# TensorE's program with all 64 tiles of an image written out in place of loops of two tiles

**Profile.** The page is one execution under the profiler, slowest core; times in us unless marked ns, Lnnn a source line. Parts: engine busy times, 40 slices in busy tenths (PEclk is TensorE's granted clock), DMA queues, the critical chain, the costliest instruction groups (busy, mean ns, idle before and its releaser), DMA issues.

```text
span 30717.8 us, 1385445 instructions
## 1 busy us (share of the span) xinstructions
PE 26059.6 (85%) x615700; PEld 14515.8 (47%) x615700; DVE 25452.3 (83%) x14889; ACT 16799.3 (55%) x25555; POOL 22962.0 (75%) x9284
## 2 busy tenths in 40 slices
PE   7888878888888878888788887888978888788897
PEld 4445444444444444444444454444544454444454
DVE  7888778887788887888778888788887888778887
ACT  5555455554555545555455554555545555455554
POOL 6777767787677876778767877678867787677886
PEclk8887778887778877878778877788877888777887
DMA  3333433334333343443433334343343333433434
GB/s 78 88 87 86 88 83 88 88 88 91 82 87 88 87 92 82 91 89 86 87 86 88 88 88 85 87 92 88 86 88 88 87 89 88 84 88 86 89 88 85
DMA packets 1631138, 2677.22 MB, mean 87 GB/s; under 512 B 516736, under 2 KB 911504, under 8 KB 1485200
## 3 DMA queue, kind: packets, MB, share of 16 engines
q1 hardware_dynamic: 1625488, 2586.82, 38.4%
HBM read 1343.26 MB, written 167.77 MB: 49 GB/s over the span
## 4 chain that ended last, share of the span: by engine, by line
PE 47%; issue 18%; DVE 16%; SPq 6%; ACT 6%; DMA 3%; POOL 2%; DVEq 0%; ACTq 0%; POOLq 0%
PE pb L474 21%; PE py L487 10%; DVE big L852 8%; PE pre L436 6%; SPq L311 5%; DVE Bm L891 3%; PE py L495 2%; ACT big L656 2%; POOL big L1058 2%; PE pt L440 2%; PE pt L445 2%; DMA delta<-delta 2%; PE pre L428 2%; DVE delta L881 2%; PE pc L452 1%
## 5 line engine op out<-in xcount | busy, mean ns | idle before, releaser
L1058 POOL TENSOR_TENSOR big<-big,Cb 128x1024 f32<-128x1024 f32 x8192 | 21007.4, 2588 | 6154.6 <-DMA Cb<-c_scratch 3762.5
L852 DVE TENSOR_TENSOR_SCAN big<-big,pb 128x1024 f32<-128x1024 f32 x8192 | 18525.4, 2275 | 3561.6 <-PE pb L474 3498.2
L474 PE MATMUL pb<-Bm,duT 32*32 32x128 f32 x524288 | 11489.7, 312 | 2771.9 <-DVE big L852 1599.7
L656 ACT ACTIVATE big<-delta,A_s 128x508 f32<-128x508 f32 x16384 | 10534.2, 706 | 4676.3 <-DMA delta<-delta 4632.4
L474 PEld LDWEIGHTS pb<-Bm,duT 32*32 32x32 f32 x524288 | 8825.8, 118 | 7774.7 <-issue 7722.5
L487 PE MATMUL py<-big,sum_s 128*32 128x256 f32 x65536 | 5408.4, 457 | 169.4 <-POOL big L1058 148.4
L487 PEld LDWEIGHTS py<-big,sum_s 128*32 128x32 f32 x65536 | 1934.5, 124 | 3447.1 <-issue 2551.3
L428 PE MATMUL pre<-xw,conv_w 128*128 128x512 f32 x4096 | 2356.2, 658 | 108.1 <-DMA xw<-in_x_dram 92.8
L891 DVE TENSOR_TENSOR Bm<-pt,sum_s 128x2048 f32<-128x2048 f32 x1024 | 2315.9, 2262 | 84.5 <-PE pt L445 84.5
L689 ACT ACTIVATE tmp<-pre,chan_s 128x512 f32<-128x512 f32 x1024 | 701.9, 685 | 2450.8 <-PE pre L436 2450.6
L436 PE MATMUL pre<-u,dt_w 128*128 128x512 f32 x2048 | 1983.1, 1069 | 66.0 <-ACT delta L690 60.3
(11 more groups left out here) (92 smaller groups left out, 14056.7 us busy)
## 6 DMA issues: line engine op xcount, KB each, us to landing
delta<-delta SPq DMA_DIRECT2D x16384, 64.0 KB, 2.0
Cb<-c_scratch SPq DMA_DIRECT2D x4096, 256.0 KB, 6.8
xw<-in_x_dram SPq DMA_DIRECT2D x512, 128.0 KB, 5.8
acc_scratch<-ostage SPq DMA_DIRECT2D x512, 128.0 KB, 2.5
xw<-xT_scratch SPq DMA_DIRECT2D x512, 128.0 KB, 5.6
big<-acc_scratch SPq DMA_DIRECT2D x32, 2048.0 KB, 26.6
xin<-in_x_dram SPq DMA_DIRECT2D x256, 128.0 KB, 6.7
xT_scratch<-xout SPq DMA_DIRECT2D x256, 128.0 KB, 6.2
```

Source lines behind the costliest of these rows:

```text
L474: mm = pe.matmul(to[32 * c:32 * c + 32, :, STEP * k:STEP * k + STEP], duT[r:r + 32, d, k, 32 * h:32 * h + 32], Bm[r:r + 32, d, k, 4 * c:4 ...
L656: act.activation(decay[:, d, h, :, nh, 1:L], step, ACT.Exp, scale=A_s[:, o, h, nh:nh + 1]).then_inc(exp_done, 1)
L852: dve.tensor_tensor_scan(hid[:, unit % 8, :], a, pb[:, unit % 2].rearrange("p s t -> p (s t)"), 0.0, ALU.mult, ALU.add).then_inc(scan_done, 1)
L1058: pool.tensor_tensor(v, v, Cb[:, d, :, 2 * sp:2 * sp + 2, :].rearrange("p n s t -> p s n t"), ALU.mult).then_inc(mulc_done, 1)
```

**Starting point.**

- time, median of 3 runs: 30877.99 us (30868.01 to 30928.25)
- profiled execution: 30719.47 us, span 30717.8 us
- TensorE matmul busy: 26059.6 us, 85%
- VectorE busy: 25452.3 us, 83%
- GpSimd busy: 22962.0 us, 75%
- ScalarE busy: 16799.3 us, 55%
- instructions, all engines: 1385445, of which 615700 matmuls and 615700 weight loads
- instruction fetch (queue q8): 5385 packets, 88.23 MB
- chain that ended last: TensorE 47%, issue 18%, VectorE 16%

**Reference program.**

```python
def mamba(seq, p):
    xz = jnp.einsum('blc,ec->ble', seq, in_w)
    x, z = (xz[..., :di], xz[..., di:])
    x = silu(causal_conv(x, conv_w, conv_b))
    xdbl = jnp.einsum('bld,ed->ble', x, xp_w)
    dt, Bm, Cm = ...
    delta = jax.nn.softplus(jnp.einsum('blr,dr->bld', dt, dt_w) + dt_b)
    y = selective_scan(x, delta, -jnp.exp(A_log), Bm, Cm, Dp)   # h = exp(d*A)*h + d*u*B; y = h.C
    return jnp.einsum('bld,cd->blc', y * silu(z), out_w)

def run_bidir(seq, p):
    return 0.5 * (mamba(seq, p) + jnp.flip(mamba(jnp.flip(seq, 1), p), 1))

x_rec = 0.5 * (run_bidir(rows of x) + run_bidir(columns of x))
x = silu(group_norm(x_rec, 4 groups) * gn_w + gn_b) + x
x = x + einsum(box_mean_3x3(x), conv_w) + conv_b
```

**Patch.** TensorE's tiles go through a new helper: inside the loop over the images the body is emitted 64 times, with the tile's number a constant of the program, and there is no inner loop. The other four engines keep theirs. The range of `turns` (which tiles transpose a part of x) is written for tile numbers up to 28, the tiles that the first loop covers.

```diff
-                self.turns = 1 <= at <= 2
+                self.turns = 1 <= at <= 2 * LOOP
                 self.turned = self.turns or at == 2 * LOOP + 1
+
+        def unrolled(eng, start, body, flush):
+            with eng.Fori(0, B) as b:
+                start(b, b * PER_IMAGE)
+                for i in range(PER_IMAGE):
+                    body(b, Tile(b, i, i, i // 2))
+                flush(b, b * PER_IMAGE + PER_IMAGE)
+                yield b
...
-            for b in phases(pe, start, body, flush):
+            for b in unrolled(pe, start, body, flush):
```

**Forecast.** No engine was taken as full: TensorE and VectorE hand two PSUM buffers back and forth, so TensorE's stops stop VectorE. 224 stops x 2.7 us = 605 us off 30878 gives 30270 us, 8 times in 10 between 29900 and 30620.

**Outcome.** Change in run time: -2.8%.

The changed kernel takes 30036.62 us (30027.19 to 30121.94), the kernel before, run beside it, 30903.12 us (30868.01 to 30972.08): a ratio of 0.9723, with a 95% interval from 0.9697 to 0.9749. By the medians 866 us are saved.

A forecast was written before the change was run, and what follows sets the result against it.

The forecast's parts named there:

- the stop lies on the path: At each loop pass's opening, VectorE idles 5.14 us waiting for TensorE's first product, so the stop is not in slack.
- What a stop is: TensorE sits 2.6 to 4.2 us without visible reason before a pass's first product, which takes 1.96 us against 1.14.
- The size: Removing 28 stops per image, 224 in all, at 2.7 us each saves 605 us of 30878.
- the trial in the trace: In the kernel before, looped tile pairs take 112.98 and 112.12 us, written-out pairs 109.7: 2.4 to 3.3 us less.
- The deduction of 0.15 us for the other engines' loops: Gain per pair taken as 2.7 us, not 2.85, because the other engines' passes stay.
- The count of 224: Stops at TensorE's loop passes that the change removes: 28 per image, 224 in all.
- Instruction traffic: Should hardly move from 88.23 MB: at 64 bytes for each of 1385445 instructions, loops are already fetched anew every pass.
- The way to slower: Straight code starves for instructions, 2.6 us in each of 448 looped tiles: 582 us more, 31460 us; slower chance 0.08.
- The clock: Higher gains left open if TensorE's faster first products carry through the tile; no size given.

**Why the prediction was right, and where its sizes were off.**

The forecast was 30270 us, between 29900 and 30620, faster. Measured: 30036.62 us, inside the range; 866 us saved where 605 were forecast.

**The main cause** is TensorE's stop at each taken backward branch, while it waits for code. A pass of two tiles is about 4900 instructions of TensorE, an estimated 313 KB of code at 64 bytes each (80.43 MB over TensorE's 1253341 in the changed kernel). At its end the sequencer stood 4.4 us in the median before it went on, 208 times, 920 us in all, and each time a packet of code landed 1.4 us (median) before it did. Against the kernel before, the straight program has a ratio of 0.9723; the same program with an empty stop of 6.7 us put in at the 208 places has 1.0077, with one of 4.2 us 0.9877, and with one of 2.0 us 0.9751. Loops of four tiles in place of two, with 96 branches in place of 208, gave 485 us of the saving while most tiles stayed in loops.

**That the stop lies on the path** was right. It was read from VectorE's idle 5.14 us in front of the first scan of one row pass. Over all passes this wait was 5.6 us on rows and 1.9 us on columns in the mean, and in the changed kernel it is 0.1 us on both; over the run VectorE waits 927 us less for products. What the stop costs is its length less about 2 us of slack, in which VectorE still scans the tile before.

**What a stop is** was read too simply. The forecast took the 2.6 us in front of 62 of a row product's 64 matmuls for the whole stop of a row pass. On rows there are two stops: 4.3 us at the branch, and these 2.6 us after two matmuls, because the loop's first instruction lay at the end of a 16384-byte packet of code. Sixteen empty instructions ahead of the loop took the second stop away in all 104 row passes, and with all loops kept that gave 321 us. Together with the 475 us that 208 empty stops of 4.2 us cost (0.9877 less 0.9723, of 30860 us), this makes 796 of the 855 us that the ratio of 0.9723 stands for. Between the profiled spans it is less, 206 and 329 of 692 us; the rest was not taken apart. The Trainium skill, "Runtime: NRT & Kernel Launch", section "Instruction fetch mechanics", says that prefetch is sequential, in 16 KiB blocks, and that a taken branch to code outside the window waits for a fetch; the packets of 16384 bytes and the 4.4 us here agree.

**The size** is the term that was off: 605 us forecast, 866 us measured. It was 2.7 us a pass, taken from one looped pair of tiles in each half of one image against three starts of written-out tiles. The mean over all passes before was 114.95 us on rows and 111.59 us on columns, where the forecast took 112.98 and 112.12; a pass saved 4.7 us on rows and 2.3 us on columns, where the forecast's own rows gave 3.3 and 2.4. In the changed kernel a pair takes 110.27 and 109.31 us, close to the 109.7 us that the written-out tiles had promised. So the trial in the trace was a good one, and its "before" side was read from a row pair that four in five of the others exceed. The deduction of 0.15 us for the other engines' loops had no ground: their branches take 0.05 us. The count of 224 was 16 too high, since the last branch of a loop falls through.

**Instruction traffic** was to stay. It fell from 88.23 to 80.43 MB, 476 packets, or 2.3 for each branch that was taken. On rows one of them came of where the loop began: with the 16 empty instructions ahead of it 107 packets fewer were fetched. What the others held is not shown; code fetched ahead past the end of the pass would fit. That loops are fetched anew in every pass was right for TensorE, but the 64 bytes an instruction that it was read from came out by chance: in the changed kernel the same division over all engines gives 58.

**The way to slower**, a straight program that starves for code once in each tile, did not come: the time that TensorE stood in front of a product without a visible reason fell from 1112.7 to 452.6 us. But a small part of it is there. Of the 452.6 us, 338 are 160 stops of over 1 us, in 140 of the 512 tiles, and 158 of them end 1.2 to 1.8 us after a packet of code lands, where of matmuls picked at random one in eight does. Before, 120 such stops, 274 us, stood apart from the passes' openings. No run took them away, so their cost is not known.

**The clock** was left open as a further gain, and the change touched it little: 0.810 granted in the mean against 0.796. In the changed kernel the first product of a tile mostly runs at 2.4 GHz (1.14 us in the median, over 1.7 us in 44 of 504 tiles), but the second mostly at 1.2 GHz (1.96 us in the median, over 1.7 us in 315 of 504): at the tiles that open at 9065 and 9119 us, waits of 1.4 to 1.7 us for VectorE and ScalarE stand ahead of it. With four unused matmuls, 3.6 us of them, at the 208 places of the straight program, the ratio was 0.9705: the tile before took 1.5 us longer on rows, but the tile behind began at the higher clock and took 2.3 us less.

**What to carry to other kernels.**

A loop whose pass is long code can cost a stop at each taken branch; look for it in front of the pass's first instruction, with "issue" as its reason, and see whether the next engine stands idle right behind it. What it is worth is its length less the slack of the engine that waits, times the branches taken, averaged over many passes and not read from one. Before writing everything out, fewer branches or another place of the loop's start in the program may give a good part: here more than half (96 branches for 208) and about a third (the start moved by 16 instructions).

**What the runs showed of the hardware.**

- A taken branch at the end of a pass of about 4900 instructions held TensorE for 3.4 to 5.3 us, until 1.4 us (median) after a packet of code had landed. With passes twice as long it was 4.3 us on rows and 3.7 on columns (medians). In the other engines, whose passes are 75 to 170 instructions, a branch took 0.045 to 0.056 us. That the length of the code makes this difference fits, but no run tested it.
- Where the loop begins within a 16384-byte packet of code made a second stop of 2.6 us in each row pass; 16 instructions ahead of the loop took it away, for 321 us by the ratio and 206 between the spans.
- Straight code of TensorE waits for code at times: 160 stops of over 1 us in front of a product, 338 us in all, 158 of them ending 1.2 to 1.8 us after a packet lands.
- An empty semaphore instruction on TensorE's sequencer took 155 ns from one to the next when many stood in a row.
- 832 extra matmuls of 128 x 512 at the 208 places of the straight program cost no time that can be told from zero (0.9705 against 0.9723): they delayed one tile, and the next ran at a higher granted clock (0.835 in the mean against 0.810).
